# Reordering the opening of a four-layer graph attention kernel

**Profiler page.** How to read it: one execution, slowest core, us unless ns; L and a number is a source line. 1 busy time by engine, 2 the same in 40 slices (tenths; PEclk the granted TensorE clock), 3 DMA queues, 4 the chain that set the end, 5 groups by cost and what they waited for, 6 DMA issues and landing times.

```text
span 439.8 us, 6988 instructions; the slowest of 8 cores (435.3 to 439.8 us)
## 1 busy us (share of the span) xinstructions
PE 421.9 (96%) x2658; PEld 272.4 (62%) x2658; DVE 372.8 (85%) x641; ACT 262.2 (60%) x414; POOL 74.2 (17%) x78
## 2 busy tenths in 40 slices
PE   7689989999999999999999999999999899999896
PEld 6579984445545455454554545555545478989796
DVE  4869789899989998686897998978988986989794
ACT  2648158499987886575866878668587022433300
POOL 2066242200000500000000200000600001715350
PEclk9989899999999999999999999999999999999999
DMA  6930003030330203302123022020210110000011
GB/s 197 309 105 1 1 5 95 2 96 0 97 96 2 96 3 95 99 3 95 27 70 97 2 97 72 25 95 16 81 48 3 51 46 1 2 1 1 1 48 49
DMA packets 9265, 24.58 MB, mean 56 GB/s; under 512 B 2320, under 2 KB 3088, under 8 KB 9232
## 3 DMA queue, kind: packets, MB, share of 16 engines
q1 hardware_dynamic: 9232, 24.14, 17.8%
HBM read 22.95 MB, written 1.18 MB: 55 GB/s over the span
## 4 chain that ended last, share of the span: by engine, by line
PE 86%; DVE 6%; issue 1%; ACT 0%; DVEq 0%
PE ps L1452 49%; PE ps L1460 17%; PE ps L1573 7%; PE ps L1557 3%; PE ps L1536 3%; PE ps L1349 2%; DVE tiles L705 2%; PE ps L1381 1%; PE ps L1328 1%; PE ps L1363 1%; PE ps L1423 1%; DVE x_all L731 0%; PE ps L1473 0%; ACT h_t L1025 0%; PE ps L1502 0%
## 5 line engine op out<-in xcount | busy, mean ns | idle before, releaser
L1452 PE MATMUL ps<-tiles,v 128*128 128x512 f32 x512 | 229.4, 596 | 0.0
L705 DVE SCALAR_TENSOR_TENSOR tiles<-r_row,batch_cols,mask_gt 128x1024 f32<-128x1024 f32 x127 | 159.4, 1284 | 25.0 <-PE ps L1452 25.0
L1452 PEld LDWEIGHTS ps<-tiles,v 128*128 128x128 f32 x512 | 93.8, 190 | 105.3 <-issue 102.6
L1189 ACT ACTIVATE sign<-r_row,batch_cols 128x1024 bf16<-128x1024 f32 x128 | 136.1, 1136 | 30.9 <-PE ps L1557 28.8
L1460 PE MATMUL ps<-v,tiles 128*128 128x129 f32 x768 | 94.1, 282 | 3.6 <-DVE tiles L705 3.4
L1460 PEld LDWEIGHTS ps<-v,tiles 128*128 128x128 f32 x768 | 90.8, 197 | 5.9 <-issue 3.4
L438 POOL TENSOR_TENSOR rstd<-var_eps,minus_half 128x8 f32<-128x8 f32 x8 | 17.2, 2150 | 187.4 <-DVE var_eps L560 182.4
L1197 ACT ACTIVATE z<-ps 128x1024 f32<-128x1024 f32 x15 | 15.4, 1024 | 35.8 <-issue 24.2
L1573 PEld LDWEIGHTS ps<-w_heads,work_t 128*128 128x128 f32 x256 | 30.8, 192 | 9.5 <-issue 9.5
L1177 ACT ACTIVATE v<-h,batch_cols 128x128 f32<-128x128 f32 x120 | 36.5, 389 | 0.0
L705 DVE SCALAR_TENSOR_TENSOR tiles<-r_row,q,mask_gt 128x1024 f32<-128x1024 f32 x28 | 35.8, 1308 | 0.2
(11 more groups left out here) (162 smaller groups left out, 338.2 us busy)
## 6 DMA issues: line engine op xcount, KB each, us to landing
scale_row<-scales_d SPq DMA_DIRECT2D x16, 512.0 KB, 4.8
r_row<-row_exps_d SPq DMA_DIRECT2D x15, 512.0 KB, 5.7
tiles<-adj_t_in SPq DMA_DIRECT2D x7, 512.0 KB, 10.8
scales_d<-scale_t SPq DMA_DIRECT2D x64, 1.0 KB
out<-x_all SPq DMA_DIRECT2D x4, 256.0 KB, 2.0
x_all<-x_in SPq DMA_DIRECT2D x2, 256.0 KB, 2.9
work_t<-adj_t_in SPq DMA_DIRECT2D x1, 512.0 KB, 5.5
x_all<-x_in SPq DMA_DIRECT2D x1, 512.0 KB, 7.7
```

Source lines behind the costliest of these rows:

```text
L705: nc.vector.scalar_tensor_tensor(tiles[:, k, :], r_row[:, m % ROWS, :], q_j, mask[:, k, :], ALU.max, ALU.mult).then_inc(tile_ready, 1)
L1189: nc.scalar.activation(sign[:, k, :], r_row[:, m % ROWS, :], ACT.Sign, bias=batch_cols[:, b, MINUS_Q, k, hd:hd + 1]).then_inc(sign_ready, 1)
L1452: last = nc.tensor.matmul(acc_t(m, half), v[:, m % 2, k, 0:D], tiles[:, k, half * HALF:(half + 1) * HALF], start=(k == 0), stop=(k == T - 1))
```

**Old kernel.**

| | before |
|---|---|
| median of 3 runs, us | 441.51 |
| the profiled execution's own time, us | 441.62 |
| its span on the slowest core (core 0), us | 439.8 |
| spans of the 8 cores, us | 435.3 to 439.8 |
| busy share: TensorE, VectorE, ScalarE, GpSimd | 96%, 85%, 60%, 17% |
| TensorE's share of the chain that ended last | 86% |

**Task.**

```python
def _L0_gnn_ref(h, adj, W, a):          # layers 2 and 3 are alike (2 adds an elu)
    Wh = einsum('bnf,fo->bno', h, W)
    s_src, s_dst = Wh @ a[:F], Wh @ a[F:]
    e = leaky_relu(s_src[:, :, None] + s_dst[:, None, :], 0.2)
    attention = softmax(where(adj > 0, e, NEG_BIG))
    return attention @ Wh
def _L1_gnn_ref(x, adj, W, a, avg_w, avg_b):   # 8 heads
    hW = einsum('bnd,hde->hbne', x, W)
    e = leaky_relu(s1[..., :, None] + s2[..., None, :], 0.2)
    att = where(adj > 0, softmax(e), NEG_BIG)
    out_h = sigmoid(einsum('hbnm,hbmd->hbnd', att, hW))
    return einsum('hbnd,h->bnd', out_h, avg_w[0]) + avg_b[0]
```

**Patch.** Only the opening, up to the end of map 1, is changed:

- transfers: the weights of layer 0 are issued between the two halves of x, a small weight on ScalarE's queue, and the second batch's x behind adjacency tile 2 instead of tile 1;
- ScalarE takes the sign of adjacency tile 1 ahead of the copies of the first row, scales the value tiles 2 to 7 of map 0 (before, VectorE scaled tiles 1 to 7 in one operation), and goes through the remaining signs and copies in another order;
- VectorE norms the second batch in two halves, one between tiles 2 and 3 and one between tiles 3 and 4, and makes mask 1 between the halves of tile 0; the exponents of map 1 and the maxima for layer 1 come at other places;
- TensorE turns and multiplies the second batch in halves between products, runs `mean(0)` after the first products, spreads the head scores over four places among the products of map 1, and computes 49 products of `ones` with `ones`, whose result nobody reads, at seven places, after four more of them in the warm-up.

```diff
-WARM_UP = 30
+WARM_UP = 34
...
         wa_rest_ps = ps[:, 6, 2 * V2 + D + 2 * H:2 * V2 + D + 2 * H + 4]
-        warm_ps = ps[:, 7, 0:P]
+        warm_ps, spare_ps = ps[:, 7, 0:P], ps[:, 5, 0:P]
         wa_heads_ps = ps[:, 6, 2 * V2 + D:2 * V2 + D + 2 * H]
...
         col_max_ready, drop_ready, args_ready = sem("col_max_rdy"), sem("drop_ready"), sem("args_ready")
-        top_ready, first_value = sem("top_ready"), sem("first_value")
+        top_ready, first_value, later_value = sem("top_ready"), sem("first_value"), sem("later_value")
         v_ready, head_v_ready, tile_ready = sem("v_ready"), sem("head_v_ready"), sem("tile_ready")
...
             sp.dma_start(x[:, 0, 0:TH], x_h[0, :, 0:TH]).then_inc(x_in[0], 16)
-            sp.dma_start(x[:, 0, TH:], x_h[0, :, TH:]).then_inc(x_in_rest, 16)
-            sp.dma_start(a_cols[:], a_h).then_inc(w_loaded, 16)
             sp.dma_start(w_out[:, 0], w_out_h[:, 0]).then_inc(w_loaded, 16)
             sp.dma_start(w_wide[:, 0, 0:D], w_in_h[:, 0, :]).then_inc(w_loaded, 16)
+            sp.dma_start(x[:, 0, TH:], x_h[0, :, TH:]).then_inc(x_in_rest, 16)
...
                 sp.dma_start(adj_rows[:, jt, :], adj_t_h[jt * P:(jt + 1) * P, :]).then_inc(adj_in[jt], 16)
-                if jt == 1:
+                if jt == 2:
                     sp.dma_start(x[:, 1], x_h[1]).then_inc(x_in[1], 16)
...
+            def second_norm(half):
+                l, ts = norm_index(0, 1), slice(TH * half, TH * half + TH)
+                row_stats(0, 1, half)
+                dve.wait_ge(stats_done, 2 * l + half + 1)
+                for it in range(T)[ts]:
+                    last = nc.vector.bn_aggr(mom[:, l, it, :], stats[:, it, :])
+                if half == 0:
+                    last.then_inc(first_moments, 1)
+                    dve.wait_ge(first_moments, 2)
+                else:
+                    last.then_inc(moments_done, 1)
+                    dve.wait_ge(moments_done, l + 1)
+                    nc.vector.tensor_scalar(var_eps[:, l], mom[:, l, :, 1], EPS, None, ALU.add).then_inc(var_ready, 1)
+                nc.vector.tensor_tensor(h[:, 1, ts], x[:, 1, ts], mom[:, l, ts, 0:1].to_broadcast([P, TH, D]),
+                                        ALU.subtract).then_inc(centred, 1)
...
                 dve.wait_ge(u_ready, n + 1)
+                if m == 1:
+                    dve.wait_ge(later_value, T - 2)
                 nc.vector.tensor_tensor(factor[:], v[:, par, :, D], rstd[:, l], ALU.mult).then_inc(factor_ready, 1)
...
-                    nc.vector.tensor_scalar(v[:, 0, 0, 0:D], v_raw[:, 0], factor[:, 0:1], None, ALU.mult).then_inc(first_value, 1)
+                    first_map_value(0)
                     return
...
-            def scale_rest():
-                nc.vector.tensor_tensor(v[:, 0, 1:, 0:D], v_raw[:, 1:], factor[:, 1:].unsqueeze(2).to_broadcast([P, T - 1, D]),
-                                        ALU.mult).then_inc(v_ready, 1)
+            def first_map_value(jt):
+                nc.vector.tensor_scalar(v[:, 0, jt, 0:D], v_raw[:, jt], factor[:, jt:jt + 1], None,
+                                        ALU.mult).then_inc(first_value, 1)
...
                                                    ALU.max, ALU.mult).then_inc(half_tile, 1)
+                    if m == 0:
+                        make_mask(1)
                     dve.wait_ge(row_ready, 1 if m == 0 else 2 * row_step(m))
...
             tile(0, 0)
-            scale_rest()
-            make_mask(1)
+            first_map_value(1)
             tile(0, 1)
-            moments(0, 1)
-            centre(0, 1)
             make_mask(2)
             tile(0, 2)
+            second_norm(0)
             make_mask(3)
+            tile(0, 3)
+            second_norm(1)
             make_mask(4)
-            tile(0, 3)
+            tile(0, 4)
+            make_mask(5)
+            tile(0, 5)
+            make_mask(6)
+            make_mask(7)
             prepare(1)
-            make_mask(5)
-            tile(0, 4)
+            tile(0, 6)
             exponents(1)
-            make_mask(6)
-            tile(0, 5)
-            make_mask(7)
-            tile(0, 6)
             tile(0, 7)
...
             make_base()
+            tile(1, 5)
             read_cols(0)
             head_max(0)
-            tile(1, 5)
+            tile(1, 6)
             head_exponents(0)
-            tile(1, 6)
             first_values()
...
+            def first_map_values(lo, hi):
+                act.wait_ge(factor_ready, 1)
+                act.wait_ge(v_copied, 1)
+                for jt in range(lo, hi):
+                    nc.scalar.activation(v[:, 0, jt, 0:D], v_raw[:, jt], ACT.Copy,
+                                         scale=factor[:, jt:jt + 1]).then_inc(later_value, 1)
...
                 wait_for(act, mean_done, n)
-                wait_for(act, v_ready, n)
+                wait_for(act, v_ready, n - 1)
+                if n == 1:
+                    act.wait_ge(first_value, 2)
                 first, _, third = VALUE_BANKS[m]
...
+            act.dma_start(a_cols[:], a_h).then_inc(w_loaded, 16)
             copy_ht_piece(0, 0, 0)
...
             exps(0)
+            sign_adj(1)
             copy_first_row()
-            sign_adj(1)
+            first_map_values(2, 4)
             sign_adj(2)
+            first_map_values(4, T)
+            sign_adj(3)
             copy_mean(0)
-            sign_adj(3)
             sign_adj(4)
-            copy_ht(0, 1)
+            copy_ht_piece(0, 1, 0)
             sign_adj(5)
+            sign_adj(6)
+            copy_ht_piece(0, 1, TH)
+            sign_adj(7)
             copy_values(1)
-            sign_adj(6)
-            sign_adj(7)
-            sign_adj(0)
+            mark_few(0)
             exps(1)
-            copy_row(1)
             copy_mean(1)
-            mark_few(0)
-            off_pieces(0, 1)
             for half in range(2):
                 copy_empty(0, half)
-            off_pieces(1, 5)
+            copy_row(1)
+            sign_adj(0)
+            off_pieces(0, 4)
             copy_ht(1, 0)
-            off_pieces(5, T)
+            off_pieces(4, T)
             head_exps(0)
...
+            def turn_half(layer, b, half):
+                turn_piece(layer, b, TH * half)
...
+            def values_half(m, half):
+                values_piece(m, TH * half)
...
                         pe.wait_ge(head_v_ready, m - FIRST_HEAD + 1)
-                    elif m == 0:
-                        pe.wait_ge(first_value, 1)
-                    else:
-                        pe.wait_ge(v_ready, masked_index(m) + 1)
+                    elif m > 0:
+                        pe.wait_ge(v_ready, masked_index(m))
                     if head:
...
                             pe.wait_ge(row_ready, 2 * row_step(m))
-                if m == 0 and k == 1:
-                    pe.wait_ge(v_ready, 1)
+                if m == 0:
+                    if k < 2:
+                        pe.wait_ge(first_value, k + 1)
+                    else:
+                        pe.wait_ge(later_value, k - 1)
                 halved = k == 0 and local_row(m)
...
-            def head_scores():
+            def layer_scores():
+                pe.wait_ge(w_rest_loaded, 32)
+                pe.wait_ge(empty_ready, 2)
+                for row in range(1, W_HEADS):
+                    nc.tensor.matmul(wa_rest_ps[:, 2 * row - 2:2 * row], w_out[:, row, :], a_cols[:, row, :], start=True, stop=True)
+            def head_scores(lo, hi):
...
                 pe.wait_ge(empty_ready, 2)
-                pe.wait_ge(w_rest_loaded, 32)
-                for row in range(1, W_HEADS):
-                    nc.tensor.matmul(wa_rest_ps[:, 2 * row - 2:2 * row], w_out[:, row, :], a_cols[:, row, :], start=True, stop=True)
-                for hd in range(H):
+                for hd in range(lo, hi):
                     last = nc.tensor.matmul(wa_heads_ps[:, 2 * hd:2 * hd + 2], w_out[:, W_HEADS + hd, :],
                                             a_cols[:, W_HEADS + hd, :], start=True, stop=True)
-                last.then_inc(wa_done, 1)
+                if hi == H:
+                    last.then_inc(wa_done, 1)
+            def keep_warm(count, dst):
+                for _ in range(count):
+                    nc.tensor.matmul(dst, ones[:], ones[:], start=True, stop=True, skip_group_check=True)
...
             turn_piece(0, 0, 0)
+            keep_warm(3, warm_ps)
             pe.wait_ge(w_loaded, 48)
             nc.tensor.matmul(wa_ps, w_out[:, 0, :], a_cols[:, 0, :], start=True, stop=True).then_inc(wa_done, 1)
+            keep_warm(5, warm_ps)
             pe.wait_ge(wa_copied, 1)
...
             turn_piece(0, 0, 6)
+            keep_warm(5, warm_ps)
             values_piece(0, TH)
             values_piece(0, 6)
+            keep_warm(8, warm_ps)
             spread_max(0)
+            keep_warm(14, warm_ps)
             source_row(0)
+            keep_warm(6, warm_ps)
```

(56 more changed lines are left out.)

**After the run.** Change in run time: -0.4%.

The changed kernel takes 439.65 us (median of 7 runs, 438.66 to 440.60) against 441.47 us (440.93 to 441.78): ratio 0.996, 95% interval 0.9945 to 0.9976. It is faster by 1.8 us, not by the 5.5 us that were forecast, and lies just above the range of 433.0 to 439.5. A few executions take over 20 us longer, with the cores of one die at a lower granted clock; they are not compared here.

The account below looks back on a forecast made before the run. TensorE was taken to set the end in the first 66 us. Waits 2.3, maxima and weights 0.8, dummies -0.8 and clock 3.2 summed to 5.5 us gained, so 436.0 us, range 433.0 to 439.5.

Parts of the forecast that it names:

- two falls of the clock cost the slowest core 3.4 us, and 3.2 us of it come back: TensorE at 25 to 30 and 45 to 50 us: low clock costs 1.7 us each, 3.4 together; 3.2 expected back.
- the run of two-column head scores: Named cause of the second clock drop, 45 to 50 us, costing 1.7 us; the change splits it among products.
- the first drop follows the three pauses: Clock drop at 25 to 30 us, 1.7 us, follows TensorE's waits of 1.57, 1.01 and 1.06 us for VectorE.
- of the 3.64 us that TensorE waits in map 0, 2.3 us would be gained: TensorE's waits ahead of tile 1, second batch's transposes and tile 2: about 1.3 us kept, 2.3 us gained.
- the later maxima and the earlier weights would save 0.8 us: Heads' maxima, for which TensorE waits while map 1 ends, and earlier weights: some 0.8 us saved, an estimate.
- the dummies: Four more in the warm-up (0.45 us, half counted), eight between tiles 2 and 3 (0.5 us): about 0.8 us lost.

**Why the prediction was wrong.**

**Main cause of the measured outcome.** The change gains because TensorE's clock no longer falls in the opening; once the clock is held, its new order of work gains nothing. Before, seven of eight cores had a stretch at a lower granted clock in the first 60 us, and the slowest took 54.33 us from its first scores to the first head product; after, none had one, and the slowest took 51.30 us. With the old order and the old transfers kept and only dummy products and split head scores added, no clock fell before 60 us, that part took 51.0 us on all eight cores, and the kernel took 439.16 us (0.9941 of before, 0.9924 to 0.9958), no less of a gain than the 439.65 us (0.996) of the whole change. The transfers do not hide a gain of the order either: with both halves of x ahead of the weights again, as before, the changed kernel took 438.06 us (0.9936, 0.9915 to 0.9958), the same within noise, and reached the first head product at 61.17 to 61.84 us against 61.13 to 61.70 with the old order.

**Right: two falls of the clock cost the slowest core 3.4 us, and 3.2 us of it come back.** On the slowest core before, that part took 54.33 us, and with the old order and the clock held 51.0: 3.3 us. Of the causes named, the run of two-column head scores is shown: with the scores put back into one run, the clock fell at 40 to 50 us on two of eight cores, and split it fell there on none. That TensorE's pauses cause the first fall is shown in part: with the dummy products taken out, the granted clock fell before 30 us on two cores and the first values ran at the low rate on four (2.07 us for eight matmuls against 1.13). But "the first drop follows the three pauses" fits the slowest core only: on four of the seven disturbed cores the clock was already low between 5 and 15 us, ahead of those pauses. The Trainium skill, "TensorE: Matmul & The Clock Gate", Part 1 (the HAM clock gate), names two states of a clock gate that goes by how busy TensorE has been, 1.2 GHz when it was idle and 2.4 GHz when it was busy. This trace agrees: behind the same pause of 1.7 us the same 16 matmuls took 2.02 us on one core and 3.68 us on another, between once and twice as long.

**Failed: of the 3.64 us that TensorE waits in map 0, 2.3 us would be gained.** The measured gain is below zero: the one core before whose clock never fell (undisturbed) took 51.03 us from first scores to first head product, cores after with a whole clock in that part take 51.28 us. TensorE's pauses were moved, not removed. From the first scores to the transposes of layer 1 they add up, on that core before, to 0.45 + 0.98 + 1.58 + 1.00 + 1.06 = 5.07 us; with the new order and no dummies to hide them, on a core whose clock stayed whole, to 0.45 + 0.98 + 0.68 + 0.89 + 0.36 + 0.45 + 0.24 + 0.17 + 1.15 = 5.37 us. The prediction took TensorE alone for the limit. But on that undisturbed core VectorE was busy 4.93 to 5.00 of each 5 us from 30 to 45 us, so it was as much the limit, and the change makes it wait 3.25 us for map 1's row, whose transposes now stand behind products 6. With only that row made early again the wait fell to 0.66 us, the part fell to 50.71 us, and the kernel took 438.38 us (0.9945, 0.9929 to 0.9962). The change itself was also misread, in two places that pull against each other: six value tiles leave VectorE, not seven, and the whole second norm goes behind tile 2, not half of it.

**Failed: the later maxima and the earlier weights would save 0.8 us.** The maxima of layer 1's heads were worth 0.2 us: from the transposes of layer 1 to the first head product the undisturbed core before took 13.99 us, the one after 13.79. The earlier weights cost time. Issued between x's halves, they delay x: its first statistics start at up to 4.35 us instead of 3.48, the second half's at 6.56 to 7.89 instead of 5.32 to 5.88. With x's halves first again the changed kernel's median was 1.6 us lower; with the weights put between x's halves in the kernel before, it took 441.77 us (1.0015, 1.0003 to 1.0027). On a punctual core the first values did start earlier, at 7.00 us against 7.22 to 7.71 with x first, but x's late second half took it back: the first scores came at 10.17 us against 9.90 to 10.39.

**Mis-sized: the dummies.** 0.8 us were counted against them. Two undisturbed cores without them took 51.27 and 51.28 us from first scores to first head product, the same as with them. Nothing was counted for them ahead of the first scores, where the old order with dummies had its first scores at 10.14 to 10.70 us, against 10.54 to 12.11 without. How much of that is clock is not separated; the slowest core before ran its first eight value matmuls in 2.10 us, and in 1.16 us with the dummies.

**Missed: the clock can fall elsewhere.** "3.2 us back on the slowest core" took it for granted that no other fall takes its place. In the profiled run after, four of eight cores lost about 1.5 us at 405 us, behind a pause of 1.7 us that stood there before too, when no core lost anything. The slowest core after carries one of these. The same section of the Trainium skill calls the hardware's activity window "free-running", that is, not reset when a kernel starts; this trace agrees in that two cores with the same instructions and the same pause, which reached this place 403.36 and 403.33 us after their own start, took 3.53 and 2.02 us for the same 16 matmuls. Whether the change made this more frequent stays open: of the six variants that were profiled, five show it on one to four cores, and the one with only the transfers changed, whose clock fell in the opening as before, on none.

So the sum should have read, for the slowest core: 3.3 us of clock gained, 0.3 us lost by the new order, 0.4 us by first scores that come later (12.44 instead of 12.00 us, on a core with late x), 1.5 us by the late fall. That is the 1.1 us between the two profiled spans (439.8 and 438.7); the medians differ by 1.8 us.

**To carry to other kernels.**

Before a wait of the busiest engine is counted as a gain, look whether the engine it waits for has idle time of its own in that stretch; if both are busy for 4.9 to 5 of every 5 us, a new order only moves the waits. Where the clock falls on some cores only, compare an undisturbed core with an undisturbed core, split at common events: that separates the clock from the order of work, and shows which of them a change acts on. Short dummy products in pauses that are there anyway held the clock at no cost to the path, while small transfers moved up between the two halves of the input cost more than they gave.

**What the runs showed of the hardware.**

- The clock column can read 1.00 where matmuls run at the low rate: on the slowest core after, the first eight values took 2.05 us at 8.6 us, on others 1.13 us, and the column shows no difference. Durations of like operations are the surer sign in the opening.
- A TensorE that is busy without a gap can lose the clock: with the head scores in one run, 20 matmuls of two columns each, it fell at 40 to 50 us on three cores before and on two in the changed kernel, at 5.00 of 5 us busy.
- A fall of the clock costs about 1.66 us where TensorE is the limit (3.68 against 2.02 us for the same 16 matmuls), and only 0.3 to 0.4 us where TensorE would have waited over 1 us for VectorE right behind it.
- Two weights of 64 KB, issued behind x's first half and ahead of its second, with an 11 KB one moved to ScalarE's queue, made even the first half late: its statistics start at 3.43 to 4.35 us in the changed kernel and at 3.72 to 4.84 us in the kernel before with these transfers, against 3.39 to 3.48 us.
